# A second attention on 50-row fp32r stacks, two heads side by side in the row halves

## The edit

The stacks become fp32r: two parts instead of three, three terms instead of six, so 48 rows for a score and two more for the maximum. Two heads lie side by side, in partitions 0 to 63 and 64 to 127, so that a pair of matmuls takes the two halves. A row maximum covers both heads at once, over two PSUM banks. On diagonal blocks, TensorE adds the causal mask with bf16 matmuls of a unit matrix and a constant mask (both new inputs). Key scores use a ring of three banks, with one exponential per bank. The units run chunk by chunk instead of group by group; all keys stay in SBUF and q is loaded by chunk. The projection takes q, k and v weights that are transposed on the host and split on GpSimd at the end of the first feed-forward, projects v straight into the layout that weighing reads, and writes two parts straight from PSUM. Cut to its core:

```diff
-TERMS = ((0, 0), (0, 1), (1, 0), (0, 2), (2, 0), (1, 1))
-MAX_ROW = HD * len(TERMS)
-STACK = MAX_ROW + 3
-PARTS = 3
+SIDES = 2
+SIDE = P // SIDES
+PAIRS1 = H1 // SIDES
+TERMS = ((0, 0), (0, 1), (1, 0))
+SCORE_ROWS = HD * len(TERMS)
+PARTS = 2
+STACK = SCORE_ROWS + PARTS
...
+class QkvWeights:
+    def pool_split(self, pool):
+        pool.wait_ge(self.loaded, 16)
+        pool.tensor_copy(self.hi[:], self.raw[:]).then_inc(self.hi_ready, 1)
+        pool.wait_ge(self.hi_ready, 1)
+        pool.tensor_tensor(self.lo[:], self.raw[:], self.hi[:].bitcast(F32), ALU.subtract).then_inc(self.lo_ready, 1)
...
 class Stacks:
-        self.q = m.sb("q", [P, 2, CHUNKS, G, CHUNK], BF16)
-        self.k = m.sb("k", [P, 2, G, T], BF16)
+        self.q = m.sb("q", [P, 2, PAIRS1, CHUNK], F32R)
+        self.k = m.sb("k", [P, PAIRS1, T], F32R)
+    def load_q(self, eng, c, loaded):
+        for side in range(SIDES):
+            for t, (q_part, k_part) in enumerate(TERMS):
+                at = slice(side * SIDE + t * HD, side * SIDE + (t + 1) * HD)
+                eng.dma_start(self.q[at, c % 2, :, :].bitcast(F32).rearrange("d h n -> d (h n)"),
+                              self.q_parts[q_part, side, :, c, :, :].rearrange("d h n -> d (h n)")).then_inc(loaded, 16)
+    def load_k(self, eng, c, loaded):
+        keys = slice(c * CHUNK, (c + 1) * CHUNK)
+        for side in range(SIDES):
+            for t, (q_part, k_part) in enumerate(TERMS):
+                at = slice(side * SIDE + t * HD, side * SIDE + (t + 1) * HD)
+                eng.dma_start(self.k[at, :, keys].bitcast(F32), self.k_parts[k_part, side, :, :, keys]).then_inc(loaded, 16)
...
 def phase_qkv  # SyncE
+            for n in range(CHUNKS):
                 chunk(n)      # stores q and k, two parts each
+                if n > 0:
+                    for j in range(QK):
+                        sp.wait_ge(stored[j], STORED * n)
+                    if n == 1:
+                        sp.wait_ge(ones_rows, SIDES)
+                    stacks.load_k(sp, n - 1, stacked)
+                    if n - 1 < 2:
+                        stacks.load_q(sp, n - 1, stacked)
             for j in range(QK):
+                sp.wait_ge(stored[j], STORED * CHUNKS)
+            sp.wait_ge(stacked, Stacks.LOADS * (CHUNKS - 1 + 2))
...
 def phase_attention
-        keyed_ps = m.ps("keyed_ps", [P, 2, 2, CHUNK])
-        rows_ps = m.ps("rows_ps", [P, 2, CHUNK])
-        misc_ps = m.ps("misc_ps", [P, CHUNK])
+        keyed_ps = m.ps("keyed_ps", [P, 3, CHUNK])
+        rows_ps = m.ps("rows_ps", [P, 2, SIDES, CHUNK])
+        UNITS1 = [(c, g) for c in range(CHUNKS) for g in range(GROUPS1)]
+        LEAD = R * CHUNKS + 4
...
 # TensorE
             def row_scores(t, hp):
+                bank = take(("rows", 2 * t + hp))      # waits until the bank two slots back is read
+                for side in range(SIDES):
+                    rows = slice(side * SIDE, side * SIDE + SCORE_ROWS)
+                    last = pe.matmul(bank[:, side, 0:width], q_stack[rows, c % 2, pair, r * P:(r + 1) * P],
+                                     k_stack[rows, pair, kc * CHUNK:kc * CHUNK + width], start=True, stop=True)
+                if diagonal:
+                    for half in range(2):
+                        for side in range(SIDES):
+                            rows = slice(side * SIDE, (side + 1) * SIDE)
+                            last = pe.matmul(bank[:, side, r * P:(r + 1) * P], eye[rows, half, :], mask[rows, half, :],
+                                             start=False, stop=half == 1, skip_group_check=True)
             def key_scores(s, hp):
+                first = G * s + SIDES * hp
+                reach(pe, exped, first + SIDES - 3)
+                for side in range(SIDES):
+                    rows = slice(side * SIDE, side * SIDE + STACK)
+                    pe.matmul(keyed_ps[:, (first + side) % 3, off_of(s):CHUNK], k_stack[rows, 2 * g + hp, kb * P:(kb + 1) * P],
+                              q_stack[rows, c % 2, 2 * g + hp, off_of(s):CHUNK], start=True, stop=True).then_inc(keyed_scored, 1)
             for t in range(TURNS):
                 e = t - LEAD
+                if out_unit(t) is not None:
+                    turn_out(out_unit(t))
                 key_scores(e, 0)
+                row_scores(t, 0)
+                if max_unit(t) is not None:
+                    turn_max(max_unit(t))
                 key_scores(e, 1)
+                row_scores(t, 1)
                 weigh(e - 1)
 # ScalarE
+                    for i in range(G):
+                        act.wait_ge(keyed_scored, G * s + i + 1)
+                        if i == 0:
                             reach(act, weighted, s - 1)
+                        act.activation(probs[:, s % 2, i // SIDES, i % SIDES, off:CHUNK], keyed_ps[:, (G * s + i) % 3, off:CHUNK],
+                                       ACT.Exp, scale=HD ** -0.5).then_inc(exped, 1)
 # VectorE
+            def reduce_rows(t, hp):
+                dve.wait_ge(rows_scored, 2 * t + hp + 1)
+                dve.reduce_max(maxima[:, :, hp, r, kc], rows_ps[:, place_of["rows", 2 * t + hp] % 2, :, 0:width],
+                               AX_X).then_inc(rows_read, 1)
...
```

More of the change, by code:

```diff
@@ new lines, in load_k, with ones @@
+    def load_k(self, eng, c, loaded):
[4 more added lines that the diff above has]
+                eng.dma_start(self.k[at, :, keys].bitcast(F32), self.k_parts[k_part, side, :, :, keys]).then_inc(loaded, 16)
+    def ones(self, pool, done):
+        for side in range(SIDES):
+            rows = slice(side * SIDE + SIDE // 2, (side + 1) * SIDE)
+            reach(pool, done, side)
+            pool.memset(self.k[rows, :, :].bitcast(F32), 1.0).then_inc(done, 1)
@@ L1342, in phase_qkv @@
+def phase_qkv(nc, core, v_ones, weights, b_qkv, q_parts, k_parts, stacks):
     QK = 4
+    QK_COLUMNS = QK * P
     with ExitStack() as ctx:
         m = Mem(nc, ctx, "qkv")
[L1345 to L1351, removed]
@@ L1366, in _ @@
+        v_projected, v_ready = m.sem("v_projected"), m.sem("v_ready")
+        STORED = 16 * PARTS
+        block = m.start()
+        @block.gpsimd
+        def _(pool):
+            pool.memset(v_ones[:, :, :, HD:2 * HD], 0.0).then_inc(v_cleared, 1)
+            pool.wait_ge(v_cleared, 1)
+            pool.memset(v_ones[:, :, :, HD:HD + 1], 1.0).then_inc(v_framed, 1)
+            pool.wait_ge(v_framed, 1)
+            stacks.ones(pool, ones_rows)
         @block.sync
@@ L1368, in _ @@
             with nc.allow_non_contiguous_dma(reason="one bias per partition"):
-                sp.dma_start(bias[:], b_qkv.rearrange("(j p) -> p j", p=P)).then_inc(bias_loaded, 16)
+                sp.dma_start(bias[:], b_qkv[0:QK_COLUMNS].rearrange("(j p) -> p j", p=P)).then_inc(bias_loaded, 16)
+            sp.dma_start(v_bias[:], b_qkv[QK_COLUMNS:3 * D].rearrange("(a n) -> a n", a=1).to_broadcast([P, D])).then_inc(bias_loaded, 16)
             def chunk(n):
                 for j in range(QK):
[L1372 to L1380, removed]
@@ L1382, in _ @@
-            with sp.Fori(0, Stacks.AHEAD) as n:
-                chunk(n)
[L1384 to L1388, removed]
+                    sp.wait_ge(lo_ready, QK * n + j + 1)
+                    for part in range(PARTS):
+                        if j < 2:
+                            sp.dma_start(q_parts[part, j, :, n, :, :].rearrange("d h n -> h d n"),
+                                         parts[:, j, part, :].bitcast(F32)).then_inc(stored[j], 16)
+                        else:
+                            sp.dma_start(k_parts[part, j - 2, :, :, n * CHUNK:(n + 1) * CHUNK].rearrange("d h n -> h d n"),
+                                         parts[:, j, part, :].bitcast(F32)).then_inc(stored[j], 16)
@@ L1411, in chunk @@
                                              start=(k == 0 and i == 0), stop=(k == KD - 1 and i == 2))
                     last.then_inc(projected, 1)
-                for j in range(QK, NB):
-                    turn_values(n, j)
-            first_then_loop(pe, CHUNKS, chunk)
+                for r in range(R):
+                    if r % 2 == 0:
+                        reach(pe, v_ready, 2 * n + r // 2 - 1)
+                    at = bass.ds(n * CHUNK + r * P, P)
+                    for k in range(KD):
+                        for i, (x, w) in enumerate(((core.xt_hi, w_hi), (core.xt_hi, w_lo), (core.xt_lo, w_hi))):
+                            last = pe.matmul(v_ps[:, r, :], x[:, k, at], w[:, k, QK_COLUMNS:3 * D],
+                                             start=(r % 2 == 0 and k == 0 and i == 0), stop=(k == KD - 1 and i == 2),
+                                             skip_group_check=True)
+                    if r % 2 == 1:
+                        last.then_inc(v_projected, 1)
@@ L1418, in _ @@
+            for n in range(CHUNKS):
+                chunk(n)
         @block.vector
         def _(dve):
-            turning.dve(dve)
-            dve.wait_ge(bias_loaded, 16)
```

(118 more changed lines are left out.)

318 lines of the change are left out of this document (125 added, 193 removed).

## The computation

```python
x = x + ln(memory_attention(ln(x)))   # 16 heads of 128, segments of 64, delta rule
x = x + ln(ffn0(ln(x)))               # silu(gate) * up, hidden 1024
x = x + ln(attention(ln(x)))          # the layer that is changed
x = x + ln(ffn1(ln(x)))               # the same with int32 weights, dequantised

def attention(x):                     # 16 heads of 16, causal over all 2048 tokens
    q, k, v = heads(x @ w_qkv.T + b_qkv)
    p = softmax(q @ k.T / sqrt(16) + causal)
    return merge(p @ v) @ w_out.T + b_out
```

## Where the time went without the edit

| what | value |
|---|---|
| time, median of 3 | 1988.95 us (1986.69 to 1991.97) |
| span of the profiled execution | 1986.4 us |
| TensorE busy in the span | 1723.4 us (87%) |
| VectorE busy | 1302.0 us (66%) |
| ScalarE busy | 1102.4 us (55%) |
| GpSimd busy | 451.8 us (23%) |

### Profiler output for the unedited kernel

One profiled execution on the slowest core, in us unless ns is written; L12 is line 12 of the kernel. 1 busy time (PEld: TensorE's weight loads), 2 busy tenths in 40 slices (PEclk: granted clock), 3 DMA queues, 4 the chain that ended last, 5 costly groups with the idle time before them and its releaser, 6 DMA issues. The chain is left out here.

```text
span 1986.4 us, 36286 instructions
## 1 busy us (share of the span) xinstructions
PE 1723.4 (87%) x11248; PEld 1278.3 (64%) x11248; DVE 1302.0 (66%) x4080; ACT 1102.4 (55%) x2359; POOL 451.8 (23%) x758
## 2 busy tenths in 40 slices
PE   2999999999999999998389966798989999964997
PEld 2899988888989989997278854132322323234886
DVE  5777777777767777775724465887877878438233
ACT  3776776767766767774234532055556655642343
POOL 1222222222222222221022302211211212132232
PEclk9999999999999999999589977599989989977999
DMA  4000010000100000000400015600500400020000
GB/s 131 29 4 3 3 46 2 4 3 9 41 5 3 5 13 5 1 3 3 151 17 0 0 44 143 73 1 1 65 1 10 56 1 1 2 67 0 1 22 21
DMA packets 42437, 49.41 MB, mean 25 GB/s; under 512 B 7057, under 2 KB 35633, under 8 KB 42289
## 3 DMA queue, kind: packets, MB, share of 16 engines
q1 hardware_dynamic: 42288, 47.56, 10.6%
HBM read 36.85 MB, written 10.50 MB: 24 GB/s over the span
## 5 line engine op out<-in xcount | busy, mean ns | idle before, releaser
L1697 ACT ACTIVATE att_probs<-att_keyed_ps 128x1024 f32<-128x1024 f32 (+3 forms) x320 | 270.5, 895 | 238.6 <-PE att_keyed_ps L1645 237.9
L1630 PE MATMUL att_rows_ps<-stacks_k,stacks_q 96*128 96x512 bf16 (+3 forms) x640 | 243.9, 387 | 50.2 <-DVE att_maxima L1720 20.9
L1720 DVE TENSOR_REDUCE att_maxima<-att_rows_ps 128x1 f32<-128x512 f32 x384 | 250.5, 703 | 50.4 <-PE att_rows_ps L1630 48.1
L1630 PEld LDWEIGHTS att_rows_ps<-stacks_k,stacks_q 96*128 96x128 bf16 x640 | 62.7, 98 | 277.6 <-DVE att_maxima L1720 161.9
L840 POOL TENSOR_TENSOR mem_weighted_memory<-mem_from_memory,mem_beta 128x512 f32<-128x512 f32 x64 | 81.5, 1273 | 585.0 <-ACT mem_from_memory L1037 585.0
L1645 PE MATMUL att_keyed_ps<-stacks_q,stacks_k 99*128 99x512 bf16 (+3 forms) x640 | 173.3, 359 | 1.9 <-ACT att_probs L1697 1.2
L1037 ACT ACTIVATE mem_from_memory<-mem_read_ps,mem_inv_den 64x128 f32<-64x128 f32 x512 | 144.1, 356 | 42.0 <-DVE mem_inv_den L1136 39.1
L912 PE MATMUL mem_read_ps<-mem_memory,mem_sigma 128*128 128x129 f32 x1024 | 141.5, 280 | 22.3 <-DVE mem_memory L1157 16.2
L1661 PE MATMUL att_out_ps<-att_probs,att_v_ones 128*32 128x512 f32 (+3 forms) x1280 | 153.0, 551 | 7.6 <-POOL att_probs L1582 6.2
L521 POOL TENSOR_TENSOR ffn_hidden_lo<-ffn_hidden,ffn_hidden_hi 128x512 fp32r<-128x512 f32 x64 | 82.7, 1292 | 308.9 <-ACT ffn_hidden_hi L498 308.9
L922 PE MATMUL mem_update_ps<-mem_neg_delta,mem_sigma_k 64*128 64x128 f32 x1024 | 147.8, 285 | 3.3 <-DVE mem_neg_delta L1141 3.1
(11 more groups left out here) (252 smaller groups left out, 4490.7 us busy)
## 6 DMA issues: line engine op xcount, KB each, us to landing
stacks_q<-q_parts SPq DMA_DIRECT2D x18, 256.0 KB, 15.0
stacks_k<-k_parts SPq DMA_DIRECT2D x18, 256.0 KB, 16.8
q_parts<-qkv_parts SPq DMA_DIRECT2D x24, 128.0 KB
k_parts<-qkv_parts SPq DMA_DIRECT2D x8, 384.0 KB, 4.0
in_x<-L_attn_x SPq DMA_DIRECT2D x4, 512.0 KB, 5.9
raw_k<-L_attn_Wk SPq DMA_DIRECT2D x4, 512.0 KB, 5.1
raw_q<-L_attn_Wq SPq DMA_DIRECT2D x4, 512.0 KB, 5.8
raw_v<-L_attn_Wv SPq DMA_DIRECT2D x4, 512.0 KB, 6.5
```

Source lines behind the costliest of these rows:

```text
L1630: pe.matmul(rows_ps[:, h % 2, 0:width], q_stack[0:MAX_ROW, g % 2, c, h, r * P:(r + 1) * P], k_stack[0:MAX_ROW, g % 2, h, kc * CHUNK:kc * C ...
L1697: act.activation(probs[:, s % 2, hp, :, off:CHUNK], keyed_ps[:, hp, :, off:CHUNK], ACT.Exp).then_inc(exped, 1)
L1720: last = dve.reduce_max(to[:, kc + 1:kc + 2], ps, AX_X)
```

## A guess before measuring

TensorE was taken to bound the second attention, VectorE close behind. The attention's gain of about 40 us less some 20 us lost in the projection was summed to 25 to 30 us faster: 1960 us, range 1890 to 2030.

## Timing with the edit

Change in run time: +2.3%.

The changed kernel takes 2036.19 us (median of four, 2021.80 to 2044.93) against 1988.95 us: 1.0234 times the time before, 95% interval 1.0192 to 1.0276. The profiled execution has a span of 2032.4 us against 1986.4, 46.0 us more.

What follows compares the result with a forecast made beforehand.

Steps and rivals of the forecast that it cites:

- some 20 us: Projection: no weight turning (about 8 us saved), but 8 MB stored and about 7.5 MB loaded; ends some 20 us later net.
- The named danger: Row scores: fp32r weight loads of the halves follow one another, turn 3.3 to 3.5 us, about 2040 us; slower overall 0.28.
- the prediction's main line: Attention scores: two heads share one pass in overlapping row halves, so four pairs of matmuls cost 1.6 us a turn.
- the forecast of 2.8 us: Second attention: with hand-overs, 2.8 us a turn for 140 turns, after 20 turns of 2.0.
- 2.6 us of work: TensorE per attention turn: pairs 1.6 us, weighing 1.07, mask matmuls about 0.25; with narrower diagonals 2.6 us on average.
- Its other costs: Attention: reduction over 1,024 columns 1.25 us, exponential 0.59 us, each of the first 20 turns 2.0 us.
- forecast 53: End of the second attention: the drain, with its 20 trailing steps, takes 53 us.
- its 522 us for the attention before: Second attention of the kernel before: 160 turns of 3.04 us plus 20 trailing steps set about 522 us.
- a gain of 40: Second attention: 483 us after the change against about 522 before, a gain of about 40.
- 25 to 30: Whole kernel: attention's gain less the projection's loss makes it about 25 to 30 us faster; faster given 0.62.

Runs made afterwards that it cites:

- the late loads: Changed kernel with only chunk 0's stacks loaded ahead of the attention, the others inside it: 2013.27 us; with the added matmuls as well, 2003.84 us.

## Review

### Why the prediction was wrong

**What it said.** It forecast 1960 us (1890 to 2030): the attention about 40 us shorter, the projection about 20 us longer, net faster. Measured: 2036 us. The attention came out 12 us shorter, the projection's lead 56 us longer.

**The main cause: 16.3 MB of transfers between the projection and the first score.** With the change, 8.4 MB of fp32 parts are stored and 7.9 MB of stacks loaded before the attention may start. TensorE ended the projection 36 us after its first matmul and then idled 83 us, with the transfer engines 86% busy. With all stores put first, the loads alone took 69 us at 114 GB/s and a busy share of 98%, and stores ran at about 200 GB/s. In that run the loads began 50 us after the first projection matmul, when all stores had landed, and the first row score came 3 us after them: 121.6 us in all. In the changed kernel's mixed order it was 118.5 us. So the order hardly matters; the amount does: with only 3.1 MB loaded ahead, the lead was 81.5 us, and the kernel took 2013 us instead of 2036.

**The step that failed there.** The prediction had the volume (8 and 7.5 MB) and the rate (115 GB/s) almost exactly, and 7.5 MB at that rate is 65 us. It then let most of this hide behind the projection and wrote "some 20 us". Almost nothing could hide: a stack can only be loaded once its chunk's stores have landed, and this kernel queues a chunk's loads behind the next chunk's stores and behind GpSimd's fill of the rows of ones, for which SyncE waited the last 8.0 us. So the loads began 32 us after the first matmul, when the projection had 4 us of work left. The fill is not the cause of the lead: with the stores first no load waited for it, and the lead was 121.6 us. The kernel before loaded only 1.6 MB of stacks ahead of its attention and let 4.7 MB follow beside the first turns.

The Trainium skill's page "DMA: Bandwidth & Descriptors", section "Bandwidth", gives 341 GB/s for 1 MB from DRAM into 128 partitions, issued from GpSimd. This case's loads go to 16 partitions each, in requests of 256 KB issued from SyncE, and saturate at 114 GB/s, so the page's figure does not carry over, and the measurement decides. Why this form is so much slower was not tried.

**The named danger was not what happened.** The prediction's strongest case against itself was that the weight loads of the two row halves would follow one another, with about 2040 us. The time fits, the mechanism doesn't. The timeline of a turn of the changed kernel, at full clock (start, duration, engine, idle before it and what ended it):

```profile
1669.50 0.49 PE L1674 MATMUL att_keyed_ps<-stacks_q,stacks_k 50*128 50x512 f32 x2
1669.61 0.19 PEld L1653 LDWEIGHTS att_rows_ps<-stacks_k,stacks_q 48*128 48x128 f32 x2
...
1669.83 0.40 PE L1653 MATMUL att_rows_ps<-stacks_k,stacks_q 48*128 48x512 f32 x2
1670.30 2.29 ACT L1737 ACTIVATE att_probs<-att_keyed_ps 128x512 f32<-128x512 f32 x4
1670.96 0.19 PEld L1674 LDWEIGHTS att_keyed_ps<-stacks_q,stacks_k 50*128 50x128 f32 x2 [1.17 <-ACT att_probs L1737]
1670.97 0.50 PE L1674 MATMUL att_keyed_ps<-stacks_q,stacks_k 50*128 50x512 f32 x2 [0.73 <-ACT att_probs L1737]
```

Two weight loads (x2) take 0.19 us together, as long as one, and two matmuls 0.40: the halves overlap, as the prediction's main line had it. The Trainium skill's page "TensorEngine Tiling (Array Packing)", section "Key Properties", says that different tiles load weights and multiply in parallel; the trace agrees, with 0.19 us for two loads.

**The turn was priced at full clock: 2.97 us instead of 2.8.** Counted from the first exponential to the last row score, a turn took 416.5 us / 140 = 2.97 us, against 3.08 before; the forecast of 2.8 us is 24.5 us less in all. The prediction had no term for TensorE's granted clock, which was on average 0.90 of 2.4 GHz in this stretch. The same instructions took less time at a higher clock. The first two lines are the 140 turns of the changed kernel and of the run with matmuls added ahead of them and behind them; the next two are turns 97 to 112 of the changed kernel and of the run with all stores first, and the last is turns 129 to 144 of the changed kernel (length; busy us of TensorE, its weight loads, VectorE, ScalarE and GpSimd; clock, transfer share, GB/s):

```profile
1330.40:1746.90 416.50, 359.99 (x2651) 135.03 (x2651) 306.76 (x327) 280.18 (x586) 75.15 (x246) 0.90 0.06 9
1337.00:1742.10 405.10, 345.89 (x2655) 130.12 (x2651) 306.54 (x327) 280.05 (x586) 75.45 (x246) 0.94 0.06 9
...
1562.73:1611.36 48.63, 42.33 (x293) 14.89 (x293) 35.99 (x38) 33.08 (x67) 7.16 (x26) 0.89 0.01 1
1568.39:1613.26 44.87, 38.05 (x293) 13.66 (x293) 36.00 (x38) 32.98 (x67) 7.21 (x26) 1.00 0.01 1
...
1657.77:1702.73 44.96, 38.06 (x293) 13.61 (x293) 36.07 (x37) 33.05 (x67) 5.51 (x18) 1.00 0.01 2
```

Where the changed kernel itself ran at 1.00, turns 129 to 144 took 44.96 us, 2.81 us each, which is the forecast. At that rate the 140 turns would take 393 us, an estimate; by it the other 23 us or so go with the clock. Why the clock was lower than before (0.96) stays open.

That the size fits at full clock is in part luck. In those 16 turns TensorE was busy 2.38 us of a turn and idle 0.43, where the prediction had 2.6 us of work (its average over all turns) and 0.2 for the hand-overs. The 0.39 us that it took for an fp32r matmul is the length of a record, and records overlap: in the projection 192 of them, half with 512 columns and half with 256, took 35.8 us together. Its other costs were right (reduction 1.22 us against 1.25, exponential 0.60 against 0.59, the first 20 turns 2.1 us each against 2.0).

What sets the turn at full clock is the hand-over to ScalarE: with a ring of three key-score banks and pairs of two, TensorE must wait in every turn for an exponential before the second pair, and in the timeline it idles 0.73 us there. With half of the exponentials left out the 16 turns took 41.97 us instead of 44.96, although ScalarE had been busy only 33.05 of them; with half of the row maxima left out they took 44.33. In the whole attention TensorE waited 48.3 us for ScalarE ahead of full key scores, against 1.0 us before. The Trainium skill's page "TensorEngine Tiling (Array Packing)", section "PSUM Bottleneck", says that tiling speeds TensorE but not the emptying of PSUM; the trace agrees, with those 48.3 us.

**The drain grew more than forecast: 62.5 us, forecast 53, before 47.4.** After the last row score, 20 steps of key scores, exponentials and weighing remain. ScalarE is busy 42.3 us in them instead of 36.0, because four exponentials of 0.60 us replace two of 1.02. At a like clock (0.94 against 0.95 before) the drain took 58.1 us, 11 us more than before, which is the change's own cost. The rest goes with TensorE's granted clock: with the same instructions in the drain it took 58.1 us at a mean clock of 0.94, 62.5 at 0.83, 74.3 at 0.64 and 77.6 at 0.59. Matmuls added to the drain were followed by a clock of 0.92 and 1.00, but they cost time themselves, and the total hardly moved; what sets the clock of a given execution stays open.

**The balance.** Lead +56.4, row scores -27.3, drain +15.1, the rest +1.8: 46.0 us slower. Put on the same stretches, the forecast's terms are +20 for the lead, -54 for the row scores (432 us for 486) and +5.6 for the drain: 28 us faster. The miss of 74 us is the lead with 36, the row scores with 27, the drain with 9.5 and the rest with 2. With the lead as forecast and all else as measured the change would still have cost about 10 us, an estimate.

The prediction's own sums slip in three places. Its terms for the attention (140 turns of 2.8 us, 20 of 2.0 and a drain of 53) make 485 us, not 483; its 522 us for the attention before leave 36 us for a drain that took 47.4; and a gain of 40 less a loss of 20 is 20, not 25 to 30. On the trace's stretches the terms give 28 us, so the slips cancelled by luck.

### What to carry to other kernels

Where a stage ends in a round trip through DRAM, divide the bytes by the rate that the trace shows for that form of transfer, stores and loads together, and put the sum against what can run beside it after the first store has landed. Here 8.4 MB at about 200 GB/s and 7.9 MB at 114 make about 110 us, an estimate, against a projection of 36. Load ahead of a barrier only what the next stage reads first. When an engine is made faster, price the turn by its chain of hand-overs (bank written, read, free again), not by the largest of the engines' sums. Compare the granted clock of a stretch before explaining its length: in this case the same 16 turns took 48.63 us at 0.89 and 44.87 us at 1.00.

### What the runs showed of the hardware

- Loads of 256 KB into 16 partitions ran at 114 GB/s with the transfer engines 89% and 98% busy; stores of 256 KB from 128 partitions reached 197 GB/s at a share of only 0.51.
- The record of one full-height fp32r matmul of 512 columns is 0.39 us long, that of its weight load 0.19; two in row halves are recorded as 0.40 us for both matmuls and 0.19 for both loads.
- The 140 turns with exponentials took 405.1 us at a mean clock of 0.94 and 416.5 at 0.90, with the same instructions. The granted clock of a drain in which TensorE waits in every turn differed between executions of the same instructions from 0.59 to 0.94, and the drain's length with it from 77.6 to 58.1 us. The changed kernel's four times spread over 23 us. With matmuls added to the first turns and the drain they spread over 4 us, but with the late loads as well over 21 us, so the added work does not steady the time.
